# Attention with a convolution threaded through it: the order of copies, turns and stores inside the mixed steps

## The chip, the cores and the metric

One core of one Trainium2 chip runs the whole program. The metric is device time in microseconds (us) of one execution, measured on the chip; the median of three runs stands for a kernel. A profile is one more execution with the hardware profiler on, and has a time of its own.

## What is computed

Four images of 128 channels and 64x64 pixels go through one block. First an attention with linear cost, whose second set of heads comes out of a 5x5 convolution; then, token by token, two of 16 experts. All of it is in float32.

```python
x = x + conv_ref(ln_c(x), ...)          # first half of the block
t = to_tokens(x)
t = t + ffn_ref(ln_t(t), ...)           # top 2 of 16 experts, per token
# inside conv_ref
qkv = conv(x, w_qkv)                    # 1x1, 128 -> 384 channels
agg = conv(conv(qkv, w_dw, groups=384), w_pw, groups=48)   # 5x5 per channel, then 8 -> 8
q, k, v = relu(..), relu(..), ..        # 16 heads from qkv, 16 from agg, 8 wide
kv  = einsum('bhnd,bhne->bhde', k, [v, 1])
out = einsum('bhnd,bhde->bhne', q, kv)  # numerators and denominators
out = conv(out[..., :-1] / (out[..., -1:] + eps), w_proj) * scale + beta
```

## The kernel before

**Stages.** PE runs `first_half_pe` for images 0 to 3 (the heads of qkv), then `second_half_pe` for images 0 to 3 (the heads of agg), then the expert stage. Each half is an attention in three parts: for a first half the q k v products (L856), for both halves the *kv part* (turns L719 and L723, products L733), and a *loop* of eight steps over blocks of 512 tokens. A step of the loop makes numerators in two halves (L749), divides on VectorE (L1238, L1245), turns the quotients back (`turn_back`, L759), copies them on ScalarE (`turned_back`, L1053), projects the block of the step before (`project`, L767), and adds it to x1 on VectorE (`add`, L1250).

**The convolution.** It is 192 *groups* of 8 channels, 48 per image, each of four matmul products (L843) into one PSUM bank, bank 0 for even groups and bank 1 for odd ones. ScalarE copies an even group out (L1108), VectorE an odd one (L1326 or L1328); a group's first product waits for the copy of the group two before it. These groups are threaded through three first halves (images 1 to 3) and three second halves (images 0 to 2), 32 per stage: in a first half 6 in the q k v part, 10 in the kv part, 16 in the loop (two per step, four calls of `convolve(0, 2)`); in a second half 11 ahead of the loop, 16 in it and 5 in a tail behind it. Halves with groups in them are called *mixed*. Groups are numbered 0 to 31 within a stage below.

**The queue on SP.** `serve` goes through the groups in order. For group g it waits for its products, issues the loads of group g+4 (L368 windows, 256 KB, and L369 patch, 144.5 KB), waits for the copy of g, and issues the store of its sums (L386, 128 KB). SP is one engine with one queue, and what it issues later stands behind what it issued before. In first halves 1 to 3 the three stores of q, k and v of that image (`store_conv_in`, L344, 2312 KB each) are put in between, and in first half 3 and the second halves the loads of agg (L374, 2048 KB each).

**Norms threaded in.** In the loop of first halves 0 to 2 the layer norm of the next image runs along (`ahead`): `ln_turn` (PE, L651), `ln_stats` (VectorE, L693, L697), `ln_deviation` (ScalarE, L676), `ln_factors` (VectorE, L703, L705), `ln_norm` (ScalarE, L682, four activations), one step later `ln_back` (PE, L659), then `ln_out` (L671, on VectorE for even blocks and ScalarE for odd ones). In the loop of the second halves the norm ahead of the experts runs along, three to five steps behind (`along`): `turn` (PE, L886), `stats` (VectorE), `deviation` (ScalarE, L1134), `factors` (VectorE), `normalise` (ScalarE, L1149), `back` (PE, L895), `turned_out` (ScalarE, L1140) and `logits` (PE, L902). In mixed second halves `back` and `turn_back` write the same PSUM bank.

Every engine works in the order in which its code is written, and semaphores hold it where it needs another engine; nothing else sets the order.

Of the kernel before, what the change touches and what calls it, by code (L numbers as in the profile page):

```python
# [25 lines left out]
NB = 8  # L26
# [15 lines left out]
PER_STAGE = 32  # L42
# [13 lines left out]
def build(nc, x, w_qkv, w_dw, w_pw, w_proj, bn_gamma, bn_beta, gate_w, gate_b, w1, w2, w3, out):  # L56
# [12 lines left out]
    with ExitStack() as ctx:  # L69
# [242 lines left out]
        def _(sp):  # L312
# [85 lines left out]
            for b in range(1, B):  # L398
                first = (b - 1) * PER_STAGE
                if b > 1 and b + 1 < B:  # L400
                    next_image(b)
                serve(first, first + 6)
                for j in range(3):
                    store_conv_in(b, (j,))
                    serve(first + 6 + j, first + 7 + j)
                serve(first + 9, first + (PER_STAGE if b < B - 1 else 18))
# [305 lines left out]
        def attention_pe(pe, half, b, convolve, between=None, ahead=None, along=None):  # L712
# [65 lines left out]
            for n in range(NB):  # L778
                convolve(0, 2)
                if n + 1 < NB:  # L780
                    numerators(2 * n + 2)
                convolve(0, 2)
                if ahead is not None:
                    ln_turn(pe, ahead, n)
                if along and not mixed(half, b):
                    along[0](n)
                if n:
                    project(n - 1)
                convolve(0, 2)
                if n + 1 < NB:  # L790
                    numerators(2 * n + 3)
                if ahead is not None and n:
                    ln_back(pe, ahead, n - 1)
                if along:
                    along[1](n)
                convolve(0, 2)
                turn_back(n)
                if along and mixed(half, b):
                    along[0](n)
# [6 lines left out]
        def _(pe):  # L806
# [68 lines left out]
            def second_half_pe(b, earlier, convolve):  # L875
# [29 lines left out]
                def along_first(n):  # L905
                    if 0 <= n - 2 < NB:
                        turn(n - 2)
# [105 lines left out]
        def attention_act(act, half, b, evacuate, between=None, ahead=None, along=None):  # L1013
# [43 lines left out]
            for n in range(NB):  # L1057
                if n + 1 < NB:
                    denominators(2 * n + 2)
                if ahead is not None:  # L1060
                    ln_deviation(act, ahead, n)
                if n + 1 < NB:
                    denominators(2 * n + 3)
                if ahead is not None:
                    if n >= 2:
                        ln_out_act(act, ahead, n - 2)
                    ln_norm(act, ahead, n)
                if half:
                    evacuate(1)
                if along:  # L1070
                    along(n)
                turned_back(n)
                evacuate(1 if half else 2)
# [5 lines left out]
        def _(act):  # L1079
# [51 lines left out]
            def second_half_act(b, earlier, evacuate):  # L1131
# [21 lines left out]
                def along(n):  # L1153
                    works = (turned_out, n - 5), (deviation, n - 3), (normalise, n - 3)
                    if mixed(1, b):
                        works = (deviation, n - 3), (normalise, n - 3), (turned_out, n - 4)
                    for work, m in works:
                        if 0 <= m < NB:
                            work(m)

                attention_act(act, 1, b, evacuate, None if earlier is None else lambda: gates(earlier), along=along)
                for n in range(NB, NB + DEPTH):
                    along(n)
                    evacuate(1)
# [38 lines left out]
        def attention_dve(dve, half, b, evacuate, between=None, ahead=None, along=None, later=None):  # L1203
# [48 lines left out]
            for n in range(NB):  # L1252
# [4 lines left out]
                if ahead is not None:  # L1257
                    ln_stats(dve, ahead, n)
# [6 lines left out]
                if ahead is not None:  # L1265
                    ln_factors(dve, ahead, n)
                    if n >= 2:
                        ln_out_dve(dve, ahead, n - 2)
                evacuate(2)
            if along:  # L1270
                along[0](NB - 3)
            add(NB - 1)
            if along:
                along[1](NB - 3)
# [357 lines left out]
```

How the kernel before makes its waits and increments, by code:

```python
        def after(eng, name, count):  # L296
            if not (isinstance(count, int) and count < 1):
                eng.wait_ge(sm(name), count)
# [5 lines left out]
        def pause(eng, semaphore, value):  # L305
            eng.wait_ge(semaphore, value)
            eng.sem_inc(sm("paused"), 1)
# [2 lines left out]
        @block.sync  # L311
        def _(sp):
            def load_image(b):
                sp.dma_start(xin, x_chan[:, bass.ds(b, 1)].rearrange("c a h w -> c (a h w)")).then_inc(sm("x_in"), 16)
            load_image(0)
            sp.dma_start(pw_turned, w_pw.rearrange("n i a b -> i (n a b)"), allow_slow_non_contiguous=True)\
                .then_inc(sm("pw_turned"), 16)
            sp.dma_start(w_order.rearrange("j (h d) c -> j h (d c)", h=HEADS), w_rows).then_inc(sm("ordered"), 16)
            sp.dma_start(dw_order.rearrange("j (h d) t -> j h (d t)", h=HEADS), dw_rows).then_inc(sm("ordered"), 16)
            sp.wait_ge(sm("pw_turned"), 16)
            for j in range(3):
                sp.dma_start(pw_order[j].rearrange("(h i) o -> h i o", h=HEADS), pw_rows[j]).then_inc(sm("ordered"), 16)
            sp.wait_ge(sm("ordered"), 16 * 5)
# [7 lines left out]
            sp.dma_start(gw[:, :], gate_w).then_inc(sm("setup_in"), 16)  # L333
            sp.dma_start(gb[:, :], gate_b.rearrange("(a e) -> a e", a=1).broadcast_to([128, E])).then_inc(sm("setup_in"), 16)
            sp.wait_ge(sm("pad_made"), 2)
            sp.dma_start(rows_dram[E * CAP:].rearrange("(i p) w -> p i w", p=128),
```

## Time and profile before

| | |
|---|---|
| median of 3 runs | 1626.09 us (1624.6 to 1628.75) |
| profiled execution, its time | 1632.24 us |
| its span, first to last instruction | 1630.3 us |
| mean granted TensorE clock | 0.931 of full speed |
| PE busy | 1307.4 us (80%) |
| VectorE (DVE), ScalarE (ACT), GpSimd (POOL) busy | 41%, 37%, 37% |
| chain that ended last | PE 54%, DMA 12%, issue 10%, POOL 8%, DVE 6%, ACT 5%, SP's queue 4% |

The profiled execution took 6.15 us longer than the median of the other runs. A busy share is a mean over stages with different limits, so the table says only that PE is the engine to look at; which wait ends last is read stage by stage. The first half of image 0 ends at about 147 us of the span, the mixed first halves at 307, 468 and 605 us, the mixed second halves at 724, 848 and 967 us, and the last second half and the routing at about 1080 us; the rest is the expert stage.

### The profile page before, as it was taken

To read this page: it belongs to the slowest core of one execution; us is meant where nothing else is said; L and a number is where in the kernel's file an instruction comes from. 1 tells how busy PE (TensorE), PEld (TensorE's weight loads), DVE (VectorE), ACT (ScalarE), POOL (GpSimd) and SP (SyncE) were. 2 spreads that over 40 slices of the span, in tenths; PEclk is the share of its full clock that TensorE was granted. 3 is DMA by queue.
4 is the path that set the end of the run, shared out by engine and by line. 5 is a ranking of instruction groups with operands and counts; after the bars stand their busy time and mean duration, and the time that the engine had idled before them with its cause. 6 is when DMAs were issued, how large, how long until landed. Compare 5 with 4: busy or idle time off the path is not lost.

```text
span 1630.3 us, 29563 instructions
## 1 busy us (share of the span) xinstructions
PE 1307.4 (80%) x8185; PEld 1112.6 (68%) x8186; DVE 674.2 (41%) x1944; ACT 604.3 (37%) x1343; POOL 595.3 (37%) x660
## 2 busy tenths in 40 slices
PE   2777977887789789899899896538888889999944
PEld 2364766576657668787688684428878779999922
DVE  3454224322432221443444446554333334444466
ACT  2443313331333122342342353425544445565500
POOL 3522000200000000000672676767777776666600
PEclk9999979998999999999999998759999999999955
DMA  6563773476338777557676851623333333333289
GB/s 55 178 196 119 186 203 117 148 206 193 110 107 230 244 242 235 173 187 226 205 229 198 277 174 45 203 63 99 103 85 85 86 86 91 88 85 82 66 293 324
DMA packets 222324, 257.59 MB, mean 158 GB/s; under 512 B 28569, under 2 KB 186959, under 8 KB 220830
## 3 DMA queue, kind: packets, MB, share of 16 engines
q1 hardware_dynamic: 205342, 222.67, 47.2%
q0 software_dynamic: 16896, 33.86, 6.1%
q8 instruction: 43, 0.70, 0.2%
q14 instruction: 43, 0.35, 0.1%
HBM read 154.12 MB, written 103.61 MB: 158 GB/s over the span
## 4 chain that ended last, share of the span: by engine, by line
PE 54%; DMA 12%; issue 10%; POOL 8%; DVE 6%; ACT 5%; SPq 4%; POOLq 0%; DVEq 0%; ACTq 0%
PE ps L843 17%; PE ps L962 9%; PE ps L856 6%; POOL rows_dram L596 5%; PE ps L972 4%; DMA arena<-conv_in 4%; PE ps L733 4%; PE ps L749 3%; DMA pw_turned<-in_L_conv_w_pw_dram 2%; POOL expert_out L609 2%; PE ps L767 2%; SPq L368 2%; DMA arena<-expert_out 2%; DMA expert_out<-arena 2%; PE ps L719 2%
## 5 line engine op out<-in xcount | busy, mean ns | idle before, releaser
L596 POOL DMA_INDIRECT rows_dram<-arena x256 | 251.0, 981 | 585.3 <-DVE arena L1460 499.6
L843 PE MATMUL ps<-arena 128*128 128x256 f32 x1536 | 399.4, 395 | 65.7 <-DMA arena<-conv_in 40.3
L843 PEld LDWEIGHTS ps<-arena 128*128 128x128 f32 x1536 | 294.4, 203 | 126.1 <-issue 57.0
L609 POOL DMA_INDIRECT expert_out<-arena x272 | 268.1, 985 | 116.1 <-issue 90.6
L962 PE MATMUL ps<-arena 128*128 128x128 f32 x2176 | 268.4, 277 | 0.0
L962 PEld LDWEIGHTS ps<-arena 128*128 128x128 f32 x2176 | 254.9, 193 | 1.5 <-issue 0.3
L1549 DVE TENSOR_TENSOR arena<-arena,ps 128x512 f32<-128x512 f32 x136 | 93.5, 688 | 243.2 <-ACT arena L1178 235.1
L1183 ACT COPY arena<-arena 128x512 f32 x272 | 168.2, 618 | 60.9 <-DVE arena L1536 27.2
L1178 ACT ACTIVATE arena<-ps 128x512 f32<-128x512 f32 x136 | 81.2, 597 | 176.1 <-PE ps L962 174.1
L972 PE MATMUL ps<-arena 128*128 x1088 | 143.9, 275 | 0.4 <-issue 0.4
L569 POOL TENSOR_TENSOR x<-arena,cols 128x256 f32<-128x256 f32 x64 | 44.6, 744 | 255.8 <-DMA arena<-in_x_dram 219.9
L972 PEld LDWEIGHTS ps<-arena 128*128 128x128 f32 x1088 | 132.3, 192 | 0.6 <-issue 0.6
L1046 ACT ACTIVATE arena<-ps,cols 128x32 f32<-128x32 f32 x128 | 36.9, 288 | 198.5 <-PE ps L749 198.0
L1108 ACT ACTIVATE arena<-ps 128x256 f32<-128x256 f32 x96 | 37.7, 393 | 189.0 <-PE ps L843 189.0
L749 PEld LDWEIGHTS ps<-arena 128*128 128x128 f32 x512 | 81.4, 201 | 37.6 <-DVE arena L1245 20.1
L749 PE MATMUL ps<-arena 128*128 128x144 f32 x512 | 88.8, 301 | 21.4 <-DVE arena L1245 16.7
L1328 DVE TENSOR_SCALAR arena<-ps 128x256 f32<-128x256 f32 x64 | 27.1, 424 | 172.0 <-PE ps L843 171.9
L947 PE MATMUL ps<-ident,arena 128*128 128x128 f32 x272 | 55.7, 287 | 51.3 <-DMA arena<-rows_dram 43.2
L856 PE MATMUL ps<-arena,wqkv_t 128*128 128x512 f32 x192 | 92.4, 631 | 4.1 <-issue 2.7
L733 PEld LDWEIGHTS ps<-arena 128*128 128x128 f32 x552 | 75.3, 200 | 6.3 <-issue 3.2
L733 PE MATMUL ps<-arena 128*128 128x130 f32 x552 | 77.5, 284 | 0.3
L767 PE MATMUL ps<-arena,wproj_t 128*128 128x512 f32 x128 | 68.7, 619 | 10.6 <-ACT arena L1053 10.5
(162 smaller groups left out, 1561.1 us busy)
## 6 DMA issues: line engine op xcount, KB each, us to landing
arena<-windows SPq DMA_DIRECT2D x192, 256.0 KB
conv_in<-arena SPq DMA_DIRECT2D x12, 2312.0 KB, 15.9
arena<-conv_in SPq DMA_DIRECT2D x192, 144.5 KB
conv_out<-arena SPq DMA_DIRECT2D x192, 128.0 KB, 3.0
arena<-conv_out SPq DMA_DIRECT2D x12, 2048.0 KB, 10.3
arena<-rows_dram SPq DMA_DIRECT2D x272, 65.0 KB
arena<-expert_out SPq DMA_DIRECT2D x32, 512.0 KB, 5.3
arena<-in_x_dram SPq DMA_DIRECT2D x4, 2048.0 KB, 8.8
```

The source lines that it names most:

```text
L596: nc.gpsimd.indirect_dma_start(rows_dram[:, :], bass.IndirectOffsetOnAxis(ap=slot[:, b % 2, k, t:t + 1], axis=0), tokrows[:, b % 2, t], No ...
L609: nc.gpsimd.indirect_dma_start(expert_out[:, :], bass.IndirectOffsetOnAxis(ap=xrow[:, u, k, C:C + 1].bitcast(I32), axis=0), yr[:, u % YRIN ...
L733: last = nc.tensor.matmul(ps[:, 6, 0:130], kt[:, n % 2, q], vt[:, n % 2, q, 0:130], start=(n == 0 and q == 0), stop=(n == nk - 1 and q == ...
L749: last = nc.tensor.matmul(num_rows(half, b, m)[:, q], query(2 * m + q), bd, start=True, stop=True)
L767: nc.tensor.matmul(ps[:, proj_bank(half, b, n), :], wproj_t[:, half], oc[:, n % 2], start=True, stop=True)\
L843: product = nc.tensor.matmul(ps[:, g % 2, 0:AG], band[:, u, dy * PT * BW * 2 + dx:(dy + 1) * PT * BW * 2:2], grid[:, dy:dy + GA, dx:dx + G ...
L856: nc.tensor.matmul(ps[:, 2 + n % 4, :], wqkv_t[:, j], xn[:, 2 * two:2 * two + 2], start=True, stop=True)\
L962: last = nc.tensor.matmul(ps[:, 2 * (u % 2) + n // 2, at_col:at_col + 128], w_up[:, u % 2, k, n * 128:(n + 1) * 128], xt[:, u % 2, k], sta ...
L972: last = nc.tensor.matmul(ps[:, 6 - u % 2, k * C:(k + 1) * C], hid[:, u % HRING, n * 256 + k * 128:n * 256 + (k + 1) * 128], w_all[:, 2 * ...
L1178: nc.scalar.activation(gs[:, u % 2], ps[:, 2 * (u % 2), :], ACT.Silu).then_inc(sm("gs_ready"), 1)
L1183: last = nc.scalar.copy(w_up[:, u % 2, k], w_all[:, bass.ds(at_w, 2 * HID)])
L1549: nc.vector.tensor_tensor(hid[:, u % HRING], gs[:, u % 2], ps[:, 2 * (u % 2) + 1, :], ALU.mult)\
```

## The change

The change moves calls; it adds and removes no arithmetic and no transfer. SP puts the stores of q, k and v of images 1 and 2 behind 16 groups instead of 6 (image 3 keeps 6). On PE `ln_back` goes behind the last products of a step; in mixed second halves `turn` goes from the end of a step to the head of the next one (so that it works on block n-3 there), and `logits` and `back` go ahead of the second pair of products. On ScalarE the copy of a group goes ahead of `ln_norm`, `ln_out` ahead of `ln_deviation`, and `turned_out` of a mixed second half ahead of the second denominators. On VectorE `ln_out` goes ahead of `ln_stats`.

```diff
@@ SP
-                serve(first, first + 6)
+                early = 6 if b == B - 1 else 16
+                serve(first, first + early)
                 for j in range(3):
                     store_conv_in(b, (j,))
-                    serve(first + 6 + j, first + 7 + j)
-                serve(first + 9, first + (PER_STAGE if b < B - 1 else 18))
+                    serve(first + early + j, first + early + j + 1)
+                serve(first + early + 3, first + (PER_STAGE if b < B - 1 else 18))
@@ PE, the loop of attention_pe
                 convolve(0, 2)
                 if n + 1 < NB:
                     numerators(2 * n + 2)
+                if along:
+                    along[0](n)
                 convolve(0, 2)
                 if ahead is not None:
                     ln_turn(pe, ahead, n)
-                if along and not mixed(half, b):
-                    along[0](n)
                 if n:
                     project(n - 1)
+                if along and mixed(half, b):
+                    along[1](n)
                 convolve(0, 2)
                 if n + 1 < NB:
                     numerators(2 * n + 3)
+                if along and not mixed(half, b):
+                    along[1](n)
+                convolve(0, 2)
                 if ahead is not None and n:
                     ln_back(pe, ahead, n - 1)
-                if along:
-                    along[1](n)
-                convolve(0, 2)
                 turn_back(n)
-                if along and mixed(half, b):
-                    along[0](n)
@@ PE, second_half_pe
                 def along_first(n):
-                    if 0 <= n - 2 < NB:
-                        turn(n - 2)
+                    late = 3 if mixed(1, b) else 2
+                    if 0 <= n - late < NB:
+                        turn(n - late)
@@ ACT, the loop of attention_act
                 if ahead is not None:
+                    if n >= 2:
+                        ln_out_act(act, ahead, n - 2)
                     ln_deviation(act, ahead, n)
+                if along and mixed(half, b):
+                    along[0](n)
                 if n + 1 < NB:
                     denominators(2 * n + 3)
+                evacuate(1)
                 if ahead is not None:
-                    if n >= 2:
-                        ln_out_act(act, ahead, n - 2)
                     ln_norm(act, ahead, n)
-                if half:
-                    evacuate(1)
                 if along:
-                    along(n)
+                    along[1](n)
                 turned_back(n)
-                evacuate(1 if half else 2)
+                evacuate(1)
@@ DVE, the loop of attention_dve
                 if ahead is not None:
+                    if n >= 2:
+                        ln_out_dve(dve, ahead, n - 2)
                     ln_stats(dve, ahead, n)
...
                     ln_factors(dve, ahead, n)
-                    if n >= 2:
-                        ln_out_dve(dve, ahead, n - 2)
                 evacuate(2)
-            if along:
+            if along and not mixed(half, b):
                 along[0](NB - 3)
             add(NB - 1)
             if along:
+                if mixed(half, b):
+                    along[0](NB - 3)
                 along[1](NB - 3)
```

The new functions of ScalarE split `along` in the same way: `along[0]` is `turned_out(n - 4)`, `along[1]` is `deviation(n - 3)` and `normalise(n - 3)`.

What stands where, on two engines. Lines shift by one to three in the changed file: 843 becomes 844, 1108 becomes 1111, and so on. First ScalarE, one step of the loop of first half 1, from the denominators (L1046) to the copy of the even group (L1108); L671 is `ln_out`, L676 `ln_deviation`, L682 `ln_norm`, L1053 the copy of the turned quotients. Before:

```order
L1046 ACTIVATE arena<-ps,cols 128x32
L676 ACTIVATE arena<-arena,cols 128x4
L1046 ACTIVATE arena<-ps,cols 128x32
L671 COPY arena<-ps 128x2x64 x4
L682 ACTIVATE arena<-ps,arena 128x128 x4
L1053 COPY arena<-ps 128x512
L1108 ACTIVATE arena<-ps 128x256
```

The same step now:

```order
L1048 ACTIVATE arena<-ps,cols 128x32
L672 COPY arena<-ps 128x2x64 x4
L677 ACTIVATE arena<-arena,cols 128x4
L1048 ACTIVATE arena<-ps,cols 128x32
L1111 ACTIVATE arena<-ps 128x256
L683 ACTIVATE arena<-ps,arena 128x128 x4
L1055 COPY arena<-ps 128x512
```

The group's copy has gone from last place to ahead of `ln_norm`, and `ln_out` to the step's head. Second, PE in the same loop, from the projection (L767) through the second numerators (L749), `ln_back` (L659) and `turn_back` (L759). Before:

```order
L767 MATMUL ps<-arena,wproj_t 128x512
L843 MATMUL ps<-arena 128x256 x2
L749 MATMUL ps<-arena 128x144 x2
L659 MATMUL ps<-ident,arena 128x128 x4
L843 MATMUL ps<-arena 128x256 x2
L759 MATMUL ps<-ident,arena 128x128 x4
```

And now:

```order
L768 MATMUL ps<-arena,wproj_t 128x512
L844 MATMUL ps<-arena 128x256 x2
L750 MATMUL ps<-arena 128x144 x2
L844 MATMUL ps<-arena 128x256 x2
L660 MATMUL ps<-ident,arena 128x128 x4
L760 MATMUL ps<-ident,arena 128x128 x4
```

`ln_back` has passed two products. Third, PE in the loop of second half 0, a late step, from its first products to `turn_back` (L759) and, before, `turn` (L886) behind it; L902 is `logits`, L895 `back`. Before:

```order
L843 MATMUL ps<-arena 128x256 x2
L749 MATMUL ps<-arena 128x144 x2
L843 MATMUL ps<-arena 128x256 x2
L767 MATMUL ps<-arena,wproj_t 128x512
L843 MATMUL ps<-arena 128x256 x2
L749 MATMUL ps<-arena 128x144 x2
L902 MATMUL ps<-gw,arena 128x16 x4
L895 MATMUL ps<-ident,arena 128x128 x4
L843 MATMUL ps<-arena 128x256 x2
L759 MATMUL ps<-ident,arena 128x128 x4
L886 MATMUL ps<-ident,x 128x128 x4
```

And now:

```order
L844 MATMUL ps<-arena 128x256 x2
L750 MATMUL ps<-arena 128x144 x2
L887 MATMUL ps<-ident,x 128x128 x4
L844 MATMUL ps<-arena 128x256 x2
L768 MATMUL ps<-arena,wproj_t 128x512
L903 MATMUL ps<-gw,arena 128x16 x4
L896 MATMUL ps<-ident,arena 128x128 x4
L844 MATMUL ps<-arena 128x256 x2
L750 MATMUL ps<-arena 128x144 x2
L844 MATMUL ps<-arena 128x256 x2
L760 MATMUL ps<-ident,arena 128x128 x4
```

`turn` has gone ahead of the second products, and `back`, with `logits`, from behind the second numerators to ahead of the third products, two pairs of products before `turn_back`.

## Rows read from the trace of the kernel before

**Rows 1.** Chain that ended last, kv part of first half 1 (start us, us, what).

```profile
178.47 1.73 PE ps L843 x8
...
194.53 1.74 PE ps L843 x8
...
198.04 1.75 PE ps L843 x8
199.79 6.46 SPq L368
...
217.78 3.78 PE ps L843 x8
...
227.72 1.75 PE ps L843 x8
...
231.63 0.86 PE ps L843 x4
```

**Rows 2.** Two stretches: us, busy (x instructions) per engine, PEclk, DMA share, GB/s.

```profile
182.10:217.78 35.68, 26.13 (x160) 24.06 (x160) 6.40 (x11) 7.99 (x22) 0.00 (x0) 0.87 1.08 271
342.30:378.47 36.17, 25.83 (x161) 23.77 (x161) 6.42 (x11) 8.00 (x22) 0.00 (x0) 0.87 1.08 270
```

**Rows 3.** Same chain, loop of first half 1, start of first half 2.

```profile
258.09 1.11 PE ps L843 x4
259.20 0.49 PE ps L749 x4
...
260.56 0.44 PE ps L651 x4
260.99 0.86 PE ps L767 x2
...
266.91 0.43 ACT arena L1108
...
295.42 1.98 PE ps L843 x8
...
307.50 2.71 PE ps L856 x3
```

**Rows 4.** Timeline of PE, first half 0 (start, us, engine, line, [idle before <-releaser]).

```profile
109.67 1.13 PE L767 MATMUL ps<-arena,wproj_t 128*128 128x512 f32 x2
...
124.22 0.63 PE L659 MATMUL ps<-ident,arena 128*128 128x128 f32 x4 [1.46 <-DVE arena L671]
...
138.31 1.13 PE L767 MATMUL ps<-arena,wproj_t 128*128 128x512 f32 x2 [1.26 <-ACT arena L1053]
```

**Rows 5.** Timeline of PE, loop of first half 3.

```profile
576.87 1.14 PE L843 MATMUL ps<-arena 128*128 128x256 f32 x4 [1.60 <-DMA arena<-conv_in]
...
598.00 1.98 PE L843 MATMUL ps<-arena 128*128 128x256 f32 x8 [1.05 <-ACT arena L1108]
```

**Rows 6.** Timeline of PE, loop of second half 0, start of second half 1.

```profile
659.72 1.04 PE L843 MATMUL ps<-arena 128*128 128x256 f32 x4
...
686.09 0.65 PE L749 MATMUL ps<-arena 128*128 128x144 f32 x4
...
689.82 0.63 PE L759 MATMUL ps<-ident,arena 128*128 128x128 f32 x4 [0.92 <-ACT arena L1140]
...
699.30 1.90 PE L843 MATMUL ps<-arena 128*128 128x256 f32 x8
...
724.62 0.60 PE L719 MATMUL ps<-ident,arena 128*128 128x128 f32 x4
```

**Rows 7.** Timeline of all engines, loop of first half 1.

```profile
264.33 0.63 PE L659 MATMUL ps<-ident,arena 128*128 128x128 f32 x4 [1.12 <-ACT arena L671]
...
265.06 1.50 ACT L682 ACTIVATE arena<-ps,arena 128x128 f32<-128x128 f32 x4 [0.87 <-PE ps L659]
```

**Rows 8.** Timeline of all engines, loop of second half 0.

```profile
687.59 0.42 DVE L1326 COPY arena<-ps 128x256 f32<-128x256 f32 x1
```

**Rows 9.** Timeline of PE, loop of second half 2.

```profile
926.87 1.14 PE L843 MATMUL ps<-arena 128*128 128x256 f32 x4 [0.72 <-DMA arena<-conv_in]
```

More of the change, by code:

```diff
@@ L1151, in normalise, with along_first, along_then @@
                     last.then_inc(sm("rows_ready"), 1)
[L1153 to L1156, printed above, removed]
+                def along_first(n):
+                    if 0 <= n - 4 < NB:
+                        turned_out(n - 4)
+                def along_then(n):
+                    works = (deviation, n - 3), (normalise, n - 3)
+                    if not mixed(1, b):
+                        works = ((turned_out, n - 5),) + works
                     for work, m in works:
@@ L1159, in along @@
                             work(m)
-                attention_act(act, 1, b, evacuate, None if earlier is None else lambda: gates(earlier), along=along)
+                attention_act(act, 1, b, evacuate, None if earlier is None else lambda: gates(earlier), along=(along_first, along_then))
                 for n in range(NB, NB + DEPTH):
-                    along(n)
+                    if mixed(1, b):
+                        along_first(n)
+                    along_then(n)
                     evacuate(1)
```

## The prediction

> **What bounds the kernel now.** PE holds the largest share of the chain, so I read the chain of waits in order of time, stage by stage, then the timelines where PE idles, and windows for the DMA.
>
> In the kv part of first half 1 [rows 1] the groups come 3.51 us apart (194.53 to 198.04). Then the chain leaves PE at 199.79 for SP's queue and the landing of a patch, and group 12 starts at 217.78. Group 5 had ended at 180.20 (178.47 and 1.73); behind it SP issued the first store (182.10), and the loads of groups 10, 11 and 12 stand behind one, two and three stores. From the first store to group 12 the DMA share is 1.08 at 271 GB/s, and the same in first half 2 [rows 2]: the transfers themselves are the limit, for 35.7 and 36.2 us. Undisturbed, group 12 would have come two paces after 198.04, at 205.06, so 12.7 us are lost, and more to the clock: the eight records of group 12 take 3.78 us where they take 1.74 at 2.4 GHz, so after the wait PE ran at 1.2 GHz (the mean granted clock of the stretch is 0.87 [rows 2]).
>
> In the loop [rows 3] four steps take 295.42 - 258.09 = 37.33 us, 9.33 each. PE's own work in one is four pairs of products (0.86), two numerators (0.49), three sets of transposes (0.44) and a projection (0.86): 6.60. Each step ends in a wait for L1108, the copy of the even group, which stands last on ScalarE, behind `turn_back`.
>
> Three smaller things. In first half 0 PE waits up to 1.46 us a step ahead of `ln_back`, for `ln_out` [rows 4]. In first half 3 a step takes (598.00 - 576.87) / 3 = 7.04, again ended by L1108, and one load came late [rows 5]. In second half 0 the late steps lose 0.92 ahead of `turn_back`, which waits for L1140 [rows 6].
>
> **The change, part by part. The stores.** Without them in the kv part group 12 of first half 1 comes at 205.06. From its start to the loop's first product took 13.85 us (217.78 to 231.63), of which some 2.4 are the low clock (3.78 less 1.74, and a little on the products behind), so the loop starts at 216.5, 15.1 earlier, and group 15 ends at 214.4 instead of 229.47 (227.72 and 1.75).
>
> But the same three stores, with the same loads between them, now meet the loop. Group 22 is the one behind all three, and it can't come sooner after group 15 than group 12 came after group 5: 217.78 - 180.20 = 37.6, so at 252.0. PE alone would be there after the 2.2 us to the loop's start, a first step of 5.5 (no `ln_back`, no projection) and two of 6.6, at 235.3. So PE waits 16.7 us here instead of 12.7 there. At the old pace the loop covered 28.6 (229.47 to 258.09), at its new one some 21, the kv part 25: the faster the loop, the less it hides. The store's wait is moved, not removed. What it costs when it comes sooner or later is bounded below.
>
> The Trainium skill, "DMA: Bandwidth & Descriptors", Specifications, puts the limit of a core's HBM traffic at about 358 GB/s. By it, as an estimate, the same bytes would land in 27.0 us instead of 35.7, and each of the two stages would be 8.7 us shorter than I make it. The trace disagrees, at 271 GB/s with the engines full, and the sum goes by the trace.
>
> **The loop of first halves 1 and 2.** ScalarE copies the even group right behind the second denominators, while PE is at its last products, so the next step's first product finds its bank free. `ln_back` now runs behind those products, 5.7 us into the step by the durations above. `ln_norm` took up its data 0.7 us after the start of `ln_back` and ran 1.50 us [rows 7], and L1053 overlaps its end by a little; so the two end some 1.8 us into the next step, ahead of the next `ln_turn` and `project`, which come 2.2 us and 2.7 us into it. VectorE's order within a step puts nothing behind a later PE instruction than before. I see no wait left and take PE's own 6.60; the bounds are 6.60 and 9.33. From group 22 four steps at 6.60 and 2.4 for the low clock make 28.8, to 280.8. The last step and the end of the stage (295.42 to 307.50, 12.1 us) hang on `ln_norm`, L1053 and the last projections in a row, which keep their order: 292.9 against 307.50, 14.6 won. First half 2 has the same rows and gets the same: 29.2 in both.
>
> **First half 0** has no groups; what it gets is `ln_out` out of the way. Five steps take 138.31 - 109.67 = 28.64 [rows 4], 5.73 each. Taking the wait of 1.46 out leaves 4.3 as one bound, 5.73 is the other. VectorE's copies now stand ahead of `ln_stats`, in time in which it waited for `ln_turn`; as the step shrinks that wait shrinks too and part of the copies shows in every second step. I take 4.7, nearer to the lower bound: 5.1 won.
>
> **First half 3** keeps its stores and their wait. Its steps could fall to about 5.9 (the 6.60 less two sets of transposes, and some 0.2 for VectorE's divisions, which then end just after the next numerators want them), but group 24 waits for a load behind two loads of agg, at 576.87 already [rows 5]. These loads are issued earlier by about the 1.05 that the copy comes sooner: 575.8, then three steps of 5.9, 593.5 against 598.00: 4.5 won (bounds 0 and 8).
>
> **Second halves 0 to 2.** ScalarE's copy of the even group does not move here: the first of its two places falls on an odd group, which is VectorE's. What moves is `turned_out`, ahead of `turn_back` by half a step, so the 0.92 goes. What is late next is VectorE's copy of the odd group, L1326: it stands behind `factors`, which waits for `deviation`, which stands behind the second denominators. In half 0 that runs from L749 at 686.09 to the end of L1326 at 688.01 [rows 6, 8], 1.92 us, and some 0.14 to reach PE, while PE has 1.80 to do (0.49, 0.87, 0.44). So 0.26 a step stays, and a late step takes 7.7 against 8.6. Over the five steps to the eighth (659.72 to 699.30, 39.6 us) I make 34.5: 5.7, 6.4, 6.9, 7.7, 7.7. Won 5.1. The tail behind it (699.30 to 724.62) loses: `turn` is one place later, so in the last step `deviation` of block 4 waits behind `turned_out`, L1053 behind both, and the projection on it, some 1.5 us; then one more `turn` and its statistics lie in the tail, 0.5. I take 2.0 (0 to 4). Net 3.1 in halves 0 and 1. In half 2 group 22's load stands behind two of agg and comes at 926.87 whatever PE does [rows 9]; only the steps behind it win: 1.3. Together 7.5. The last second half and the experts keep their order.
>
> **The sum.** 5.1 + 29.2 + 4.5 + 7.5 = 46.3. The profiled execution took 1632.24, which makes 1585.9; its time is 6.15 over the median, so against runs like those, 1626.09 less 46.3, 1580.
>
> **The rivals.** *The stores land sooner.* Only three stores, three loads and two stores of sums must be down for group 22, 8.6 of the 9.7 MB that moved; at 271 GB/s that is 31.7 us, four less a stage: 1572. For it: the loop's groups ask for less beside the stores at first. Against: the kv part's rows hold such slack too and took 35.7. Chance 0.12. With transfers at the full rate that the page above states it would be 1563; as the rows stand at 271 GB/s with a full share, that has 0.02.
>
> *The loop keeps a wait.* The norm's chain (turn, statistics, deviation, factors, norm, copy, projection) is longer than a step and only overlaps into the next; if one handover falls short the step may be 8.0: 8 steps by 1.4 is 11, 1591. If nothing comes off, 22: 1602. Chance 0.16, the last 0.04 of it.
>
> *The second halves lose.* If the tail's chain costs 5 more each, 15: 1595. Chance 0.08.
>
> *Slower.* One mechanism could do it: stores that drain far slower in the loop, beside its smaller requests. Group 22 would have to come 52 us after group 15 to undo a stage, and 61 to undo the rest as well, that is 9.7 MB at below 165 GB/s; at 65 us it is 1634. Both rows stand at 270 with a full share, so 0.03.
>
> *Nothing.* The order on each engine does change, but the two loops could be held by the DMA throughout, with the end of a stage where it was: 0.03, 1626. All gains a little larger (a tail that costs nothing, first half 3 at its 8): 1570, 0.03.
>
> **How the numbers follow.** The forecast itself has 0.53, 1580, by its own bounds 1571 to 1589. To leave out no more than 2 in 10 the range goes down to 1562, where the stores land after 31.7 us and the tails and first half 3 stand at their better bounds, and up to 1600, just short of the loop that gains nothing. A measurement of this kernel tells 0.3% (4.9 us) from no change. Faster 0.94, within 0.03, slower 0.03.
>
> **What the profile should show.** Kv part of first halves 1 and 2: no DMA wait, the loop at about 216 us of the span less 5. In their loops: waits for a patch at groups 21 and 22, the second long, then steps of 6.6 with no wait for L1108. First half 0: steps of 4.7. Second halves: no wait ahead of `turn_back`, a short one for VectorE ahead of the first products, a longer wait ahead of the last projection. The prediction is wrong if the loop's DMA wait is under 8 us or over 25, or if a step behind it takes over 7.5.

## The result, and the profile after

The changed kernel takes 1576.57 us (median of 4 runs, 1574.35 to 1577.83), the kernel before 1627.42 (4 runs): a ratio of 0.9687, 95% interval 0.9666 to 0.9708, 50.9 us less. The forecast was 1580. Run once more in a later series of runs it took 1588.04 against 1633.67, a ratio of 0.9716 (0.9694 to 0.9739), 45.6 us less; the forecast of 46.3 lies between the two. In the later series the kernel before took 1632 to 1635 us, so kernels of different series are compared below by their ratios to it.

In the profile's shares of the chain by engine PE has risen from 54% to 63% and DMA fallen from 12% to 9%:

```profile
PE 63%; DMA 9%; DVE 8%; issue 7%; SPq 5%; POOL 4%; ACT 4%; POOLq 0%; DVEq 0%; ACTq 0%
```

Stage by stage (us, from the starts of the stages on PE; "again" is the profile of the second series):

| stage | before | forecast gain | after, gain | again, gain |
|---|---|---|---|---|
| first half 0 | 147.3 | 5.1 | 140.4, 6.9 | 140.2, 7.2 |
| first half 1 | 160.2 | 14.6 | 143.1, 17.1 | 145.6, 14.6 |
| first half 2 | 160.6 | 14.6 | 143.1, 17.5 | 146.7, 13.8 |
| first half 3 | 137.5 | 4.5 | 130.8, 6.7 | 131.7, 5.9 |
| second half 0 | 119.0 | 3.1 | 113.6, 5.5 | 113.1, 5.9 |
| second half 1 | 123.5 | 3.1 | 121.6, 2.0 | 119.9, 3.6 |
| second half 2 | 119.0 | 1.3 | 118.6, 0.4 | 119.5, -0.5 |
| the rest | 663.2 | 0 | 664.3, -1.1 | 669.4, -6.2 |

PE's timeline from the last group of the kv part of first half 1 to first half 2 (start, us, engine, line, operation, in brackets the idle time ahead and what ended it) answers to [rows 1, 3]:

```profile
206.04 1.90 PE L844 MATMUL ps<-arena 128*128 128x256 f32 x8
208.89 1.22 PE L750 MATMUL ps<-arena 128*128 128x144 f32 x8 [0.95 <-DVE arena L1237]
...
231.57 2.07 PE L844 MATMUL ps<-arena 128*128 128x256 f32 x4 [5.67 <-DMA arena<-conv_in]
...
242.04 2.07 PE L844 MATMUL ps<-arena 128*128 128x256 f32 x4 [4.37 <-DMA arena<-conv_in]
...
248.29 1.03 PE L844 MATMUL ps<-arena 128*128 128x256 f32 x4
...
251.38 1.03 PE L844 MATMUL ps<-arena 128*128 128x256 f32 x4
...
257.99 1.04 PE L844 MATMUL ps<-arena 128*128 128x256 f32 x4
...
271.23 1.90 PE L844 MATMUL ps<-arena 128*128 128x256 f32 x8
...
283.49 2.04 PE L857 MATMUL ps<-arena,wqkv_t 128*128 128x512 f32 x2 [0.91 <-issue]
```

No bracket names a DMA ahead of the loop. Inside it two do: group 21 waits 5.67 us for its patch and group 22 4.37. Then three steps take 271.23 - 251.38 = 19.85, 6.62 each, and no bracket names the copy L1111 (L1108 before). Around the waits a pair of products takes 2.07 where it takes 1.03 at 248.29: 1.2 instead of 2.4 GHz, from 231.57 on and through the start of group 22's step. SP's queue in the same place shows why the loads come late:

```profile
209.85 0.55 SPq L344 DMA_DIRECT2D conv_in<-arena  x1
...
215.84 1.32 SPq L344 DMA_DIRECT2D conv_in<-arena  x1
217.20 5.03 SPq L368 DMA_DIRECT2D arena<-windows  x1
...
224.90 0.59 SPq L344 DMA_DIRECT2D conv_in<-arena  x1
225.54 6.36 SPq L368 DMA_DIRECT2D arena<-windows  x1
231.94 0.61 SPq L369 DMA_DIRECT2D arena<-conv_in  x1
```

The loads behind the second and third store need 5.03 and 6.36 us to be issued at all, where 0.54 is usual; I read that as a full queue, though no row shows how full it is. Windows from the first store to group 22 in first halves 1 and 2, and then the same in the profile of the second series (columns as in [rows 2]):

```profile
209.85:242.04 32.19, 22.16 (x112) 18.18 (x110) 13.43 (x55) 9.56 (x29) 0.00 (x0) 0.87 1.08 298
353.10:385.09 31.99, 22.11 (x111) 18.13 (x110) 13.43 (x55) 9.51 (x29) 0.00 (x0) 0.88 1.07 302
```

```profile
209.29:244.31 35.02, 21.25 (x112) 17.34 (x110) 13.43 (x55) 9.70 (x29) 0.00 (x0) 0.89 1.08 274
355.50:391.03 35.53, 22.75 (x111) 18.42 (x109) 13.43 (x55) 9.68 (x29) 0.00 (x0) 0.84 1.08 279
```

The engines are as full as before (1.08), but the same bytes of the same kernel went at 298 and 302 GB/s in one profile and at 274 and 279 in the other; before it was 271 and 270 [rows 2]. The first profile is the exception. Nine profiles here are of kernels whose three stores stand one group apart, and from the first store to the group behind all three their images 1 and 2 took 34.4 to 36.2 us in eight of them and 32 in that one.

First half 0, the projections at both ends of the five steps of [rows 4], and one row between, where VectorE's divisions hold PE:

```profile
107.79 1.12 PE L768 MATMUL ps<-arena,wproj_t 128*128 128x512 f32 x2
...
120.39 0.76 PE L750 MATMUL ps<-arena 128*128 128x144 f32 x4 [0.84 <-DVE arena L1254]
...
130.51 1.12 PE L768 MATMUL ps<-arena,wproj_t 128*128 128x512 f32 x2 [1.62 <-ACT arena L1055]
```

Five steps in 22.72 us, 4.54 each instead of 5.73. First half 3, as [rows 5]:

```profile
532.01 1.14 PE L844 MATMUL ps<-arena 128*128 128x256 f32 x4 [2.78 <-DMA arena<-conv_in]
...
549.87 1.90 PE L844 MATMUL ps<-arena 128*128 128x256 f32 x8
...
557.37 0.66 PE L720 MATMUL ps<-ident,arena 128*128 128x128 f32 x4 [0.78 <-DVE x L1259]
```

Three steps in 17.86, 5.95 each instead of 7.04, behind a load that still comes last. Second half 0, the five steps and the tail of [rows 6], then two rows of the tail of second half 1:

```profile
609.51 1.04 PE L844 MATMUL ps<-arena 128*128 128x256 f32 x4
...
628.68 1.11 PE L844 MATMUL ps<-arena 128*128 128x256 f32 x4
...
636.50 1.11 PE L844 MATMUL ps<-arena 128*128 128x256 f32 x4
...
644.32 1.11 PE L844 MATMUL ps<-arena 128*128 128x256 f32 x4
...
652.45 1.12 PE L768 MATMUL ps<-arena,wproj_t 128*128 128x512 f32 x2 [1.12 <-ACT arena L1055]
...
670.94 0.60 PE L720 MATMUL ps<-ident,arena 128*128 128x128 f32 x4
```

```profile
773.13 1.92 PE L844 MATMUL ps<-arena 128*128 128x256 f32 x4
...
777.29 1.91 PE L844 MATMUL ps<-arena 128*128 128x256 f32 x4
```

The five steps take 34.81 (39.6 before), a late one 7.82 (8.6), the tail 26.62 (25.32). No row names the wait ahead of `turn_back` any more. In second half 1's tail the same instructions ran at 1.2 GHz for a while (1.92 for a pair of products, where 609.51 in second half 0 shows 1.04).

### The profile page after: what moved, and what is told of

Its sections match the earlier page's. It is cut to its first block, busy times and chain, and to the rows that moved or that the text cites. A ratio compares the mean times of both kernels' runs of the same rounds, so it can differ in the third digit from the quotient of the medians.

```text
span 1575.4 us, 29560 instructions
## 1 busy us (share of the span) xinstructions
PE 1304.8 (83%) x8185; PEld 1114.2 (71%) x8186; DVE 673.7 (43%) x1944; ACT 602.4 (38%) x1343; POOL 594.9 (38%) x660
## 4 chain that ended last, share of the span: by engine, by line
PE 63%; DMA 9%; DVE 8%; issue 7%; SPq 5%; POOL 4%; ACT 4%; POOLq 0%; DVEq 0%; ACTq 0%
PE ps L844 19%; PE ps L964 10%; PE ps L857 6%; PE ps L974 4%; PE ps L734 4%; DMA arena<-conv_in 4%; PE ps L750 4%; PE ps L768 3%; POOL expert_out L610 2%; SPq L368 2%; DMA arena<-expert_out 2%; PE ps L720 2%; PE ps L724 2%; DMA expert_out<-arena 2%; PE ps L903 2%
## 5 line engine op out<-in xcount | busy, mean ns | idle before, releaser
L844 PE MATMUL ps<-arena 128*128 128x256 f32 x1536 | 394.8, 392 | 48.7 <-DMA arena<-conv_in 44.0
L857 PE MATMUL ps<-arena,wqkv_t 128*128 128x512 f32 x192 | 95.9, 651 | 3.4 <-issue 2.7
L1111 ACT ACTIVATE arena<-ps 128x256 f32<-128x256 f32 x96 | 37.2, 388 | 157.8 <-PE ps L844 157.8
L768 PE MATMUL ps<-arena,wproj_t 128*128 128x512 f32 x128 | 70.0, 629 | 12.9 <-ACT arena L1055 12.6
L949 PEld LDWEIGHTS ps<-ident,arena 128*128 128x128 f32 x272 | 31.2, 143 | 63.7 <-issue 33.1
## 6 DMA issues: line engine op xcount, KB each, us to landing
conv_in<-arena SPq DMA_DIRECT2D x12, 2312.0 KB, 13.8
```

What stands on the lines that cost most here:

```text
L768: nc.tensor.matmul(ps[:, proj_bank(half, b, n), :], wproj_t[:, half], oc[:, n % 2], start=True, stop=True)\
L844: product = nc.tensor.matmul(ps[:, g % 2, 0:AG], band[:, u, dy * PT * BW * 2 + dx:(dy + 1) * PT * BW * 2:2], grid[:, dy:dy + GA, dx:dx + G ...
L857: nc.tensor.matmul(ps[:, 2 + n % 4, :], wqkv_t[:, j], xn[:, 2 * two:2 * two + 2], start=True, stop=True)\
L949: last = nc.tensor.transpose(ps[:, 7 - 3 * (u % 2), k * 128:(k + 1) * 128], xrow[:, u, k, 0:C], ident[:])
```

## The experiments

Theory A is the prediction's: order and transfers are two separate things; the order alone brings the steps to PE's own work, and putting the three stores into the loop only moves their wait. Its rivals are named in each expectation. Results first (medians; "before" is of the same series):

| kernel | us | before | ratio, 95% interval |
|---|---|---|---|
| the order alone (stores at 6) | 1572.93 | 1632.11 | 0.9650 (0.9620 to 0.9679) |
| the stores alone (old order) | 1622.74 | 1632.11 | 0.9950 (0.9933 to 0.9967) |
| changed, stores 5 groups apart | 1556.86 | 1632.11 | 0.9557 (0.9531 to 0.9583) |
| changed, second halves as before | 1597.85 | 1632.11 | 0.9793 (0.9769 to 0.9817) |
| changed, again | 1588.04 | 1633.67 | 0.9716 (0.9694 to 0.9739) |
| group's copy last again | 1619.86 | 1633.67 | 0.9905 (0.9884 to 0.9926) |
| `ln_back` ahead again | 1585.26 | 1633.67 | 0.9708 (0.9692 to 0.9723) |
| `ln_out` later again | 1603.32 | 1635.22 | 0.9815 (0.9796 to 0.9835) |
| changed, every large transfer spread | 1542.15 | 1633.67 | 0.9421 (0.9400 to 0.9442) |
| the same, in halves | 1516.77 | 1635.22 | 0.9278 (0.9259 to 0.9296) |
| the same, VectorE's copy first | 1513.04 | 1635.22 | 0.9259 (0.9241 to 0.9277) |
| old order, halves spread | 1568.45 | 1634.63 | 0.9594 (0.9577 to 0.9611) |

**The order alone.**

```diff
-                early = 6 if b == B - 1 else 16
+                early = 6
```

> The changed kernel with only the stores' place undone (behind 6 groups in images 1 and 2 too). Theory A, the wait for the stores is only moved by the change: the kv parts wait again (group 12 some 37.6 us behind group 5) and the loops run without any DMA wait at 6.6 a step from the first on; a first half then takes 84.3 to its loop and 57.6 from there, 141.9, against 143.06 in the changed kernel: 1574, the same as the changed kernel (1570 to 1580). Theory B, the stores' move is itself worth most of the 15 us that the kv part wins: 1600 or more.

First halves 1 and 2 take 140.5 and 141.6 us, where A expected 141.9. The wait is back in the kv part of first half 1 (PE's timeline):

```profile
199.34 3.48 PE L844 MATMUL ps<-arena 128*128 128x256 f32 x8 [4.10 <-DMA arena<-conv_in]
210.17 3.55 PE L844 MATMUL ps<-arena 128*128 128x256 f32 x8 [5.38 <-DMA arena<-conv_in]
```

4.10 and 5.38 idle here, 5.67 and 4.37 in the changed kernel's loop: the wait was moved. B is out. The order without the stores' move is as fast as the whole change or faster: its interval overlaps that of the changed kernel's first series and lies below that of the second. In the second profile, whose stores land at the usual rate, first halves 1 and 2 of the changed kernel take 145.6 and 146.7, so there the stores' move costs some 5 us a stage; the prediction's own waits, 16.7 in the loop against 12.7 in the kv part, say 4.

**The stores alone.** The kernel before with the first hunk of the change only.

> The kernel before with only the stores' place changed (behind 16 groups in images 1 and 2). Theory A: the old loop's pace lets PE reach group 22 some 26.5 us after the loop's first product and the transfers let it go at about 32 (34.1 after group 15's end), so most but not all of the wait hides in the slow steps: a first half of 153 instead of 160, 1613 (1608 to 1619). Theory B, the move is worth the kv part's whole wait: 1597 or less. If slow steps and wait did not overlap at all: 1627.

Faster by 0.5%, some 8 to 9 us, a little over half of what A expected (its 1608 to 1619 was missed) and a quarter of B's. First halves 1 and 2 take 156.0 and 154.0. PE's timeline in the loop of first half 1 (the copy of the group is L1109 here):

```profile
237.55 2.08 PE L844 MATMUL ps<-arena 128*128 128x256 f32 x4 [3.89 <-DMA arena<-conv_in]
249.23 2.07 PE L844 MATMUL ps<-arena 128*128 128x256 f32 x4 [6.64 <-DMA arena<-conv_in]
261.28 1.11 PE L844 MATMUL ps<-arena 128*128 128x256 f32 x4 [1.21 <-ACT arena L1109]
270.57 1.11 PE L844 MATMUL ps<-arena 128*128 128x256 f32 x4 [1.20 <-ACT arena L1109]
```

Part of the wait hides in slow steps, as A said; but group 22 came 37.0 us after group 15's end in both, not 34.1, which takes back 3 of the 7 us in first half 1. First half 2 won 6.6 all the same, and first half 3, whose code is that of the kernel before, took 140.3 instead of 137.5.

**The changed kernel again.**

> The changed kernel as it is, once more beside the others. If the time in which three stores and their loads land belongs to the kernel, group 22 comes 34.1 us behind group 15's end again and the ratio to before is 0.9687. If it differs from execution to execution of the same bytes (34 to 38 us, as the other kernels here show it), group 22 comes elsewhere between 34 and 38 and the ratio moves by up to 0.005.

Group 22 came 36.9 and 37.4 us behind group 15's end (34.1 and some 34 in the first profile), at 274 and 279 GB/s, and the ratio moved by 0.0029. So the time in which the stores land is not the kernel's alone, and a comparison of two kernels by one profile each can be off by 3 to 4 us a stage. Whether the execution or the chip sets it is open: the later series ran on several chips, and the record doesn't name that of the first.

**The second halves undone.** All four engines' code for the second halves as before, the rest as changed.

> The changed kernel with the second halves' order of before on all engines (first halves and stores as changed). Theory A, the second halves' part of the change is worth the 7.8 us that their three stages shrank by: 1584 (1580 to 1588). Theory D, what a late step wins the tail and a lower clock give back in the next stage: 1577, the same as the changed kernel.

The second halves take 117.5, 124.4 and 119.6 us against 113.1, 119.9 and 119.5 in the second profile of the changed kernel: 8.9 in all, which is also the whole difference of the two spans (1595.0 and 1586.1). By medians it is 9.8, and by ratios to the kernel before 0.77% or 12.6 us (against the first series 1.06%), so A's 7.8 was low and its 1580 to 1588 was missed; D is out.

**Which move of the order does it.** Three undone one at a time:

```diff
@@ ACT, group's copy last again (first halves)
-                evacuate(1)
+                if half:
+                    evacuate(1)
                 if ahead is not None:
                     ln_norm(act, ahead, n)
...
                 turned_back(n)
-                evacuate(1)
+                evacuate(1 if half else 2)
@@ PE, ln_back ahead again
+                if ahead is not None and n:
+                    ln_back(pe, ahead, n - 1)
                 convolve(0, 2)
-                if ahead is not None and n:
-                    ln_back(pe, ahead, n - 1)
                 turn_back(n)
```

For `ln_out` later it is the change's own hunks on ScalarE and VectorE, reversed.

> The changed kernel with one thing undone: in first halves ScalarE's copy of the even group stands last in a step again, behind the copy of the turned quotients. Theory A, this copy's place alone set the step: behind group 22 the steps of first halves 1 and 2 go back from 6.6 to about 9.3 (4 to 5 steps, 11 to 13 us a stage) and those of first half 3 from 5.95 to about 7.04 (3 to 5 us): 1605 (1598 to 1612). Theory E, the move of ln_back behind the last products and of ln_out ahead did half of it or more: steps of at most 8, 1590 or less.

> The changed kernel with one thing undone: ln_back stands ahead of a step's last products again. Theory A: its data are ready in the first third of the step and its reader follows, so PE does not wait for it in either place; steps of 6.6, the same time as the changed kernel (within 4 us). Theory E, ln_back's place is part of what brings the step to PE's own 6.6: a wait ahead of ln_back or of the next products of 0.5 to 1.2 a step, 8 to 20 us slower in all, 1585 or more.

> The changed kernel with one thing undone: ln_out stands behind ln_factors on VectorE and ahead of ln_norm on ScalarE again. Theory A, first half 0 owes its 6.9 us to ln_out's place alone (undoing ln_back's place or the copy's left it at 140.5), and the mixed first halves need it too little to wait for it: first half 0 at 147, the rest as it is, 1583 to 1594 by the day. Theory E, ln_out is needed early in the mixed steps too, as ln_back waits for it: steps of 7.5 or more there and 1600 or more.

PE's timelines in the loops of first half 1 behind group 22, first with the copy last, then with `ln_back` ahead, then with `ln_out` later:

```profile
257.18 1.30 PE L844 MATMUL ps<-arena 128*128 128x256 f32 x4 [2.07 <-ACT arena L1112]
267.78 1.65 PE L844 MATMUL ps<-arena 128*128 128x256 f32 x4 [2.07 <-ACT arena L1112]
278.38 1.99 PE L844 MATMUL ps<-arena 128*128 128x256 f32 x4 [2.07 <-ACT arena L1112]
```

```profile
255.43 1.04 PE L844 MATMUL ps<-arena 128*128 128x256 f32 x4
...
262.32 1.04 PE L844 MATMUL ps<-arena 128*128 128x256 f32 x4
...
269.20 1.04 PE L844 MATMUL ps<-arena 128*128 128x256 f32 x4
```

```profile
266.35 0.63 PE L660 MATMUL ps<-ident,arena 128*128 128x128 f32 x4 [0.17 <-DVE arena L672]
...
273.70 0.63 PE L660 MATMUL ps<-ident,arena 128*128 128x128 f32 x4 [0.54 <-ACT arena L672]
280.67 0.63 PE L660 MATMUL ps<-ident,arena 128*128 128x128 f32 x4 [0.17 <-DVE arena L672]
```

With the copy last a step takes 10.60 us: more than the 9.33 of [rows 3], since `ln_norm`, which waits for `ln_back`, now starts later and the copy stands behind it, and each wait of 2.07 is followed by products at the lower clock (1.65 for 1.03). First half 3, which has no norm, goes back to steps of 7.03. The run is 32 us slower than the changed kernel in the same series, more than A's 28: the copy's place carries the loop. That the move of `ln_back` would harm without it is what the order of the rows suggests; it was not run by itself.

`ln_back` ahead costs 0.27 a step (6.89) and gives back 0.8 at each loop's end (a wait of 0.90 for the last projection's L1055, 1.70 with it behind): no difference in the time, as A said.

`ln_out` later puts first half 0 back to 145.5, and nothing else undone did that; so far A. But the mixed steps need it too: one waits 0.54 and the next 0.17 for L672, a step is 7.16 on the average of 7.35 and 6.97, and first halves 1 and 2 lose 4.2 and 3.1 us. 15 us in all is E's side of the time, though its steps of 7.5 are not there. Neither theory had it right.

**Room for the stores.**

```diff
-                early = 6 if b == B - 1 else 16
+                early, step = (6, 1) if b == B - 1 else (6, 5)
                 serve(first, first + early)
                 for j in range(3):
                     store_conv_in(b, (j,))
-                    serve(first + early + j, first + early + j + 1)
-                serve(first + early + 3, first + (PER_STAGE if b < B - 1 else 18))
+                    serve(first + early + step * j, first + early + step * (j + 1))
+                serve(first + early + 3 * step, first + (PER_STAGE if b < B - 1 else 18))
```

> The changed kernel with the three stores of images 1 and 2 put 5 groups apart (behind 6, 11 and 16 groups) instead of 1. Theory A, the wait is there because three stores and their neighbours' loads stand in one full queue, and a single store (8 us at 298 GB/s) has landed before the load behind it is wanted (three groups, about 10 us): no DMA wait above 1 us in first halves 1 and 2, each 127 instead of 143, 1545 (1542 to 1556). Theory C, the transfers are too many for the stage wherever they stand, or a store by itself holds the load behind it: 8 us or more of wait stay per stage, 1560 to 1577.

133.1 and 131.9 instead of 143: two thirds of A's gain. The rest is two waits in first half 1:

```profile
209.18 3.49 PE L844 MATMUL ps<-arena 128*128 128x256 f32 x8 [3.53 <-DMA arena<-conv_in]
...
227.99 1.14 PE L844 MATMUL ps<-arena 128*128 128x256 f32 x4 [0.89 <-DMA arena<-conv_in]
```

The first is group 15's, whose load stands behind the second store, where the kv part's own products run out and groups follow each other in 2 to 3 us instead of 3.5. Next, every large transfer gets room, whole and then in halves:

```diff
@@ whole: stores behind groups
+                cuts = (6, 10, 14, 18) if b == B - 1 else (6, 10, 18, PER_STAGE)
@@ in halves: stores behind groups
+                cuts = (6, 8, 10, 12, 14, 16, 20) if b == B - 1 else (6, 8, 10, 16, 18, 20, PER_STAGE)
@@ both: second halves, loads of agg
-                mid = max(first + 8, kv_made)
+                mid = max(first + 11, kv_made)
@@ whole: second load of agg
-                serve(mid, mid + 2)
+                serve(mid, mid + 6)
@@ in halves: loads of agg for k and v
+                for j in range(4):
+                    load_agg(b + 1, (2 + j,))
+                    if j < 3:
+                        serve(mid + 3 * j, mid + 3 * j + 3)
```

Left out here are the loads of agg in first half 3, the loads of agg for q, and the code that cuts a transfer in two.

> The changed kernel with every large transfer given room: the three stores behind 6, 10 and 18 groups (image 3: 6, 10 and 14), the loads of agg behind group 18, 22 and 27 in first half 3, and in second halves the first behind 11 groups instead of 8 and the second 6 groups later instead of 2. Theory A, PE waits for a patch only where large transfers stand close together, or where SP waits for the kv part with loads due behind it: first halves 1 and 2 at 128 to 130, first half 3 at 128 (131 to 134 now), second halves 3 us less each: 1535 (1525 to 1548). Theory C, the bytes are too many and the waits come back elsewhere: 1557 or more, no better than the spread of images 1 and 2 alone.

> The kernel with every large transfer given room, with each store and each load of agg cut into two halves besides, two or three groups apart (images 1 and 2: behind 6, 8, 10, 16, 18 and 20 groups; image 3: 6 to 16 by twos; agg behind 20 to 30 by twos in first half 3, and 11, 14, 17 and 20 in second halves). Theory A, a load waits because a large transfer is ahead of it in the same queue: with half the bytes ahead no wait stays above 1 us in first halves 1 and 2 (133.9 each now, 128 then) and most of the 6.6 us go in first half 3 and 5.5 in second halves 0 and 1: some 20 us less, 1522 (1515 to 1532). Theory C, the total of bytes in these stretches is the limit, not the size of one transfer: the same waits, 1538 to 1546.

Whole, the first halves 1 and 2 take 133.9 and 134.0, with waits of 1.39 and 2.58 left in the first:

```profile
207.08 2.00 PE L843 MATMUL ps<-arena 128*128 128x256 f32 x8 [1.39 <-DMA arena<-conv_in]
...
234.68 1.14 PE L843 MATMUL ps<-arena 128*128 128x256 f32 x4 [2.58 <-DMA arena<-conv_in]
```

That missed the 128 to 130; the gain on the run before it came from first half 3 (128.8) and the second halves (111.6, 114.4, 114.2). In halves they take 127.1 and 126.8, first half 3 119.6, and first half 1 has no wait for a patch at all. Its window from the first store over 55 us shows that the bytes were not too many:

```profile
175.00:230.00 55.00, 53.98 (x340) 48.84 (x339) 21.54 (x72) 19.43 (x56) 0.00 (x0) 1.00 0.96 273
```

PE is busy for 53.98 of 55.00 us at the full clock beside a DMA share of 0.96. The Trainium skill, "Perfetto Trace Analysis", DMA Optimizations, says that splitting DMAs may let some of them start sooner and may help where the DMA engines are generally idle. Here it came with a gain (1542.15 to 1516.77) though the DMA engines were nearly full. The longest issue of a load in first half 1 fell along with it, from 6.36 us in the changed kernel to 3.18 whole and 1.64 in halves, so I put the gain down to the length of what a load stands behind. But the halves stand at other places too, and size and place were not run apart. C is out.

**VectorE's copy first,** in second halves, on top of this:

```diff
+                if half:
+                    evacuate(2)
                 if along and n >= 3:
                     along[1](n - 3)
...
-                evacuate(2)
+                if half == 0:
+                    evacuate(2)
```

> The same with one more edit: in second halves VectorE copies the odd group ahead of factors. Theory A, the wait that took the place of the one at turn_back in the second halves is VectorE's copy behind factors: 0.26 in four late steps, 1.5 in the first of them and 0.2 to 0.6 in first ones go, 2 to 3 us each, 6 to 8 us less than without the edit in the same call. Theory F, the copy ahead delays factors, norm and turned_out by as much: no difference (within 3 us).

A late step falls from 7.83 to 7.61, so the wait for the copy does go; but in the first of them PE waits 1.02 us for the divisions (L1256) instead of 1.53 for the copy. 3.7 us less by medians, with intervals that overlap: inconclusive, between A and F. In the profiles the second halves 0 to 2, the only stages that the edit touches, take 333.8 us with it and 331.7 without, so the 3.7 can't be put down to the edit. It is the kernel with the lowest median measured, 0.9259.

**The old order with the same transfers.**

> The kernel before, its order on PE, ScalarE and VectorE untouched, with only the large transfers cut in halves and spread as in the kernel that ran at 1516.77. Theory A, order and transfers are two separate gains once no load stands behind much else: the loops go at 9.33 a step from the first on (18 us a first half more than the 127 of the new order), first half 0 at 147, first half 3 and second halves some 7 each more; in all 57 to 62 us over the new order, 1572 to 1580, a ratio of 0.962 to 0.967, about what the order alone gives. Theory G, the slow loop hides the transfers anyway, so that placing them buys the old order little: 1605 or more.

Faster than A's range, 0.9594; its loops go at 9.28 (no DMA, only the copy):

```profile
249.70 1.11 PE L846 MATMUL ps<-arena 128*128 128x256 f32 x4 [1.20 <-ACT arena L1111]
...
258.98 1.11 PE L846 MATMUL ps<-arena 128*128 128x256 f32 x4 [1.20 <-ACT arena L1111]
```

So the transfers alone are worth 66 us, the order alone 59, both together 118: the two nearly add, where the stores' place in the change added nothing or cost something. G is out.

## Why the prediction was right, and where it missed

**The total** holds (1580 for 1576.57, and 46.3 for 50.9 and 45.6), and so does the mechanism of the largest term. That it is so close is in part luck: profile against profile the gain was 54.9 (1630.3 less 1575.4) in the first series and 44.2 in the second, and the forecast lies between two executions that differ by more than any of its misses.

**The wait is moved, not removed:** shown by the order alone, which loses nothing without the stores' move. The term's size was off in the first profile: from the first store to group 22 it took 32.2 us where the forecast had 35.7 and the rival 31.7 (34.1 instead of 37.6 behind group 15's end), and the two stages won 17.1 and 17.5 instead of 14.6. So there the rival, to which the prediction gave 0.12, happened nearly whole; with its four less a stage the sum is 54.3, for the 54.9 between the profiles. In the second profile the stretch took 35.0 and 35.5, and the stages won 14.6 and 13.8. Eight of the nine profiles named above stand with the forecast and one with the rival, so the term is the usual case; how fast three stores drain is not a constant of the kernel. The forecast had group 22 16.7 us later than PE could have been there; it was 13.2 in the first profile (242.04 less 222.22 + 6.61, one undisturbed step after group 20), 10.04 of it idle and the rest at the low clock, and 16.0 in the second.

**Steps of 6.6 without a wait for the copy:** 6.62. The copy's place is the cause, as the prediction had it; that `ln_out` is needed early in these steps too it did not see, and its sum could not miss by it, as both moved.

**First half 0:** 4.54 a step, not 4.7; won 6.9 to 7.2 instead of 5.1. The part of VectorE's copies that shows (0.84 ahead of numerators in the row above) was put too high, by 0.8 over the five steps. The rest lies outside them: 1.9 won ahead, 1.3 of it in one step that the kernel before ran at the low clock, and 0.9 lost behind. The kernel with the stores alone, whose first half 0 is that of the kernel before, took 145.3 for it and not 147.3, so up to 2.0 of the gain are a difference between executions.

**First half 3:** steps of 5.95 as forecast (5.9). Mis-sized was when group 24's load comes: 105.5 us into the stage instead of 108.8, 3.3 sooner and not 1.05. 1.8 of it comes from the steps ahead in the loop, each of which is shorter, and 1.5 from an earlier loop; the prediction counted one step's gain. How much of the stage's 6.7 and 5.9 is the order's is less sure than that: seven profiles with this order and these stores took 130.8 to 136.3 for it, two with the old order 137.5 and 140.3.

**Second halves:** steps right (34.81 for 34.5, 7.82 for 7.7), with the wait ahead of `turn_back` gone (`logits` and `back` stand ahead of a step's third pair of products, not its second). The tail of half 0 lost 1.3, not 2.0. Their sum, 7.8, is near the 7.5 of the forecast, but by offsetting misses: half 0 won 2.0 more ahead of these steps, half 1 lost 3.3 more in its tail than half 0, nearly all of it at the low clock, and half 2 won 0.4 instead of 1.3.

**The Trainium skill's limit,** "DMA: Bandwidth & Descriptors", Specifications, 358 GB/s for a core's HBM traffic: the stretches here reach 270 to 302 at a full share, so taking the trace's rate was right. It is the rate of these transfers: the last slice of the changed kernel's profile moved 326 GB/s.

## What to carry to other kernels

A wait behind a large transfer in an in-order queue went here wherever the transfer went; it vanished only when what stood ahead of a load was shorter than the work that the load was issued ahead of, so space large transfers out and cut them before moving them to "a better place". An engine's copy that frees a buffer for another engine belongs ahead of anything on it that waits for that other engine's later work. Undo moves one at a time: of those in the first halves one carried the loop's step, one mattered most in a stage without groups, and one was worth nothing.

## What the runs showed of the hardware

The same transfers of the same kernel, with the DMA engines at the same share of 1.08, moved 298 GB/s in one execution and 274 in another; the latter is the usual case (34.4 to 36.2 us in eight profiles of nine, 32 in one). What follows second half 2 keeps its order in every kernel here and took between 662 and 670 us from profile to profile, at a mean granted clock of 0.88 or 0.89; 662.4 and 669.4 both come from one chip and one series. What sets either was not found; the two (6.2 us in first halves 1 and 2, 5.1 in the rest) are all of the 10.7 us between the spans of the changed kernel's two profiles, and a little more. And most of the clock's price comes with the waits: in the kernel in halves, with few of them left, the mixed stages' mean clock is 0.97 to 1.00. Not all of it does: in the changed kernel the tails of second halves 0 and 1 show the same two waits (1.12 and 0.78 us), and only in half 1 did the products behind them run at 1.2 GHz.
